# Pooled maps in two row blocks, with the offset maps begun on the upper one

### What does this kernel compute?

```python
x = x + L0(_gn(x))          # deformed image, depthwise 3x3, 1x1 product
x = x + L1(_gn(x))          # below
x = x + L2(_gn(x))          # 3x3 convolution with binarized weights
x = x + L3(_gn(x))          # strip attention

def L1(x):                  # x: (B, 128, 32, 32)
    xp = reduce_window(x, add, 3x3, pad 1) / 9.0
    offset = conv2d(xp, off_w, off_b, 1, 1)               # 18 maps, 3x3 taps
    mask = 2.0 * sigmoid(conv2d(xp, mod_w, mod_b, 1, 1))  # 9 maps
    return deform_conv2d(xp, offset, mask, w, b)
```

### Which lines change?

`pool_rows` makes rows 0 to 16 in four steps and then rows 17 to 31 in four more, with a semaphore for each block. A new `pooled_parts` waits for the upper block ahead of the first tap and for the lower block ahead of the tenth, for both images. For image 0, 5 of the 10 products of `conv0(1, ...)` now stand ahead of the offset maps and 5 behind the doubled offsets. ScalarE's strip copy still waits for the lower block.

```diff
@@ -615,6 +616,13 @@
                     last.then_inc(parts_product, 1)
 
 
+            def pooled_parts(s):
+
+                pe.wait_ge(pooled_upper, since(pooled_upper, s + 1))
+                offset_parts(2 + s, img[s], w1off,
+                             {(1, 0): lambda: pe.wait_ge(pooled_ready, since(pooled_ready, s + 1))})
+
+
             def offsets(n, parts, m):
                 s = n % 2
                 table = tab[:, T_SEL:T_SEL + m]
@@ -894,15 +902,13 @@
             def layer1_start():
                 composed_weights()
                 whole = conv0_steps(1)
-                conv0(1, 0, whole - 3)
-
-                pe.wait_ge(pooled_ready, since(pooled_ready, 1))
-                offset_parts(2, img[0], w1off)
+                conv0(1, 0, whole - 5)
+                pooled_parts(0)
                 blocks(0, range(2))
                 offsets(2, 2, 27)
                 blocks(0, range(2, 4))
                 doubles(0)
-                conv0(1, whole - 3, whole)
+                conv0(1, whole - 5, whole)
                 blocks(0, range(4, TILES))
 
 
@@ -946,15 +952,9 @@
                         doubles(1)
 
 
-                    def second_parts():
-
-                        pe.wait_ge(pooled_ready, since(pooled_ready, 2))
-                        offset_parts(3, img[1], w1off)
-
-
                     pe.wait_ge(q_smp_sb, since(q_smp_sb, STEPS * s + THREE))
                     if s == 0:
-                        hooks = {(1, 0): lower_half, (1, 2): second_parts, (1, 4): second_offsets,
+                        hooks = {(1, 0): lower_half, (1, 2): lambda: pooled_parts(1), (1, 4): second_offsets,
                                  (1, 5): lambda: blocks(1, (2, 3)), (1, 6): lambda: blocks(1, (4, 5)),
                                  (1, 7): lambda: blocks(1, (6, 7))}
                         if not general:
@@ -1662,17 +1662,17 @@
                     own.step(ins)
 
 
-            def pool_rows(s, part):
+            def pool_rows(s, half, part):
                 if part == 0:
 
                     dve.wait_ge(xn_ready, since(xn_ready, nth(("L1A", "L1B")[s])))
                 else:
                     own.settle()
-                ins = pool_step(v_, s, part, 0, H)
+                ins = pool_step(v_, s, part, *((0, 17), (17, H))[half])
                 if part < 3:
                     own.step(ins)
                 else:
-                    ins.then_inc(pooled_ready, 1)
+                    ins.then_inc((pooled_upper, pooled_ready)[half], 1)
 
 
             def residual0():
@@ -1941,8 +1941,9 @@
 
                 affine_scale("L1A")
                 depthwise(1, 0)
-                for part in range(4):
-                    pool_rows(0, part)
+                for half in range(2):
+                    for part in range(4):
+                        pool_rows(0, half, part)
                 for n in range(1, K9 - PE_TAPS[1]):
                     depthwise(1, n)
                 for s in range(2):
@@ -2043,8 +2044,9 @@
                             stats("L1B")
                             affine("L1B")
                     if s == 0:
-                        for part in range(4):
-                            pool_rows(1, part)
+                        for half in range(2):
+                            for part in range(4):
+                                pool_rows(1, half, part)
                         binary_weights()
                 residual1(0, nothing if general else keep_flag)
 
```

More of the change, by code:

```diff
@@ L89 @@
     (2, "blended distances_ready doubled_ready dw0_ready l3_ah l3_at l3_csig l3_csum l3_csums l3_halo l3_maps "
-        "l3_scaled l3_sum l3_wss mask_doubled middle_copied pads_zero pooled_ready prep strip8_ready "
-        "unsigned_ready w0_ready weights_ready wide_ready"),
+        "l3_scaled l3_sum l3_wss mask_doubled middle_copied pads_zero pooled_ready pooled_upper prep "
+        "strip8_ready unsigned_ready w0_ready weights_ready wide_ready"),
     (3, "folded"),
@@ L294, in conv_preact_kernel @@
         pooled_ready = sem("pooled_ready")
+        pooled_upper = sem("pooled_upper")
         strips_ready = sem("strips_ready")
```

### Where does the old version spend its time?

The page is one execution under the profiler, slowest core; times in us unless marked ns, Lnnn a source line. Parts: engine busy times, 40 slices in busy tenths (PEclk is TensorE's granted clock), DMA queues, the critical chain, the costliest instruction groups (busy, mean ns, idle before and its releaser), DMA issues.

```text
span 231.0 us, 2734 instructions; the slowest of 8 cores (211.2 to 231.0 us)
## 1 busy us (share of the span) xinstructions
PE 213.5 (92%) x1012; PEld 124.0 (54%) x1012; DVE 165.3 (72%) x319; ACT 94.9 (41%) x157; POOL 11.9 (5%) x20
## 2 busy tenths in 40 slices
PE   0699998999999899999999999999999999999992
PEld 0435684484286785425769644488873344344330
DVE  2355367688928993892799547569967888988993
ACT  2057764162426983114559602011023436454620
POOL 8000000000000000004000000000001000000000
PEclk9999999999888888888888888888888888888899
DMA  5992000000000000000000000000000000000013
GB/s 131 279 320 105 0 1 0 0 4 0 3 0 0 0 3 0 0 0 3 0 0 4 0 3 3 0 3 0 0 0 1 0 1 0 3 0 0 6 43 138
DMA packets 3491, 6.09 MB, mean 26 GB/s; under 512 B 848, under 2 KB 1808, under 8 KB 3472
## 3 DMA queue, kind: packets, MB, share of 16 engines
q1 hardware_dynamic: 3472, 5.85, 8.1%
HBM read 4.80 MB, written 1.05 MB: 25 GB/s over the span
## 4 chain that ended last, share of the span: by engine, by line
PE 74%; DVE 11%; ACT 9%; DMA 3%; issue 2%; SPq 0%; DVEq 0%; ACTq 0%
PE psO L649 17%; PE psN L1011 11%; PE psO L1034 6%; PE psN L823 5%; PE psO L613 4%; PE psN L613 4%; PE psN L805 4%; ACT samp L1151 4%; PE psN L784 4%; DMA tab<-in_tab 3%; DVE xc L1658 3%; PE psO L718 3%; PE psN L737 3%; PE psM L626 3%; PE psN L847 2%
## 5 line engine op out<-in xcount | busy, mean ns | idle before, releaser
L649 PE MATMUL psO<-samp,w 128*128 128x512 f32 x72 | 40.0, 707 | 0.0
L649 PEld LDWEIGHTS psO<-samp,w 128*128 128x128 f32 x72 | 15.2, 222 | 17.7 <-issue 16.9
L1361 ACT ACTIVATE samp<-psN,vec 128x512 f32<-128x512 f32 x20 | 13.8, 688 | 13.3 <-PE psN L1011 13.0
L784 PE MATMUL psN<-GQt,xq 64*128 64x144 f32 x192 | 18.2, 331 | 1.0 <-DVE GQt L2010 0.7
L784 PEld LDWEIGHTS psN<-GQt,xq 64*128 64x128 f32 x192 | 15.2, 217 | 3.6 <-issue 1.6
L1151 ACT ACTIVATE samp<-psN 128x576 f32<-128x576 f32 x24 | 15.2, 653 | 4.0 <-PE psN L784 3.8
L849 PE MATMUL psN<-img,w 128*128 128x512 f32 x28 | 13.3, 614 | 0.2 <-DVE img L1874 0.2
L573 POOL TENSOR_TENSOR gst<-gst,neg_half 128x1 f32<-128x1 f32 x8 | 4.8, 604 | 151.0 <-DVE gst L1517 151.0
L596 PE MATMUL psN<-tab 128*128 128x288 f32 (+1 forms) x10 | 5.0, 644 | 8.0 <-DMA tab<-in_tab 8.0
L2010 DVE STREAM_TRANSPOSE GQt<-GTs 128x576 f32<-128x576 f32 x16 | 12.1, 766 | 0.1
L2030 DVE TENSOR_TENSOR GTs<-hf 128x576 f32<-128x576 f32 x16 | 11.5, 731 | 0.1
(11 more groups left out here) (228 smaller groups left out, 395.0 us busy)
## 6 DMA issues: line engine op xcount, KB each, us to landing
w<-in_w SPq DMA_DIRECT2D x2, 576.0 KB, 7.6
out<-yout SPq DMA_DIRECT2D x4, 256.0 KB, 2.3
x2p<-in_r SPq DMA_DIRECT2D x1, 576.0 KB, 8.6
xin<-in_x SPq DMA_DIRECT2D x2, 256.0 KB, 3.7
xin<-in_x SPq DMA_DIRECT2D x1, 512.0 KB, 7.2
tab<-in_tab SPq DMA_DIRECT2D x1, 430.0 KB, 5.9
kh_w<-in_kh SPq DMA_DIRECT2D x1, 320.0 KB, 7.1
kv_w<-in_kv SPq DMA_DIRECT2D x1, 320.0 KB, 7.3
```

The lines of the kernel that those rows point to most:

```text
L649: last = mm(dst[:, h, :], wgt[:, k, :], rhs(h, k), start=(k == 0), stop=(k == K9 - 1))
L784: last = mm(pair(s, u)[:, g, :].rearrange("p (k r c) -> p k r c", k=K9, c=SW)[:, :, :, cols], xQ[rows, t, a, e, :], w[rows, e, :, :, cols] ...
L1361: nc.scalar.activation(out, bank(m)[0:out.shape[0]], fn, **kw).then_inc(l3_act, 1)
```

### How fast was the old version?

| what | value |
|---|---|
| device time, median of 3 runs (lowest to highest) | 234.4 us (233.8 to 234.42) |
| profiled execution: its time / span of its slowest core | 232.75 us / 231.0 us |
| spans of the 8 cores | 211.2 to 231.0 us |
| TensorE matmul busy | 213.5 us, 92% of the span |
| VectorE busy | 165.3 us, 72% |
| ScalarE busy | 94.9 us, 41% |
| image 1: end of its pooling / start of its offset maps | 98.38 us / 99.92 us |
| chain that ended last, by engine | PE 74%, DVE 11%, ACT 9%, DMA 3% |

### Faster or slower?

The kernel now needs 7.9% less time.

| | before | after |
|---|---|---|
| device time, median | 234.41 us | 216.1 us |
| its executions | 233.8, 234.4, 234.42, 234.62 | 215.13, 216.0, 216.2, 232.81 |
| ratio, the execution of 232.81 us left out | | 0.921 (95%: 0.9156 to 0.9265) |
| profiled execution: time / span | 232.75 / 231.0 us | 216.0 / 214.2 us |

What follows compares the result with a forecast made beforehand. The prediction took TensorE to bound the kernel here; plus 0.2 to 0.5 us for its longer chain and minus 0.3 for the masking step came to about nothing, so it forecast 234.4 us, between 233.5 and 235.2.

Steps and rivals of the forecast that it cites:

- because the clock has fallen by then: Two tap products moved behind the doubled offsets in TensorE's chain: claimed to cost 1.11 us each at the fallen clock.
- Pooling: VectorE's pooling in two blocks: upper 17 rows end near 57.2 instead of 59.24, lower 15 near 60.1.
- TensorE's wait ahead of the maps: After five tap products, done by 57.05, TensorE was to wait 0.2 us before the offset maps.
- Its wait within the maps for the lower block: After the first nine taps of the maps (about 2.4 us), TensorE was to wait about 0.4 us for the lower rows.
- TensorE's chain up to the last block transposes of image 0: TensorE's chain was to get 0.2 us longer, and up to 0.3 us more for the dearer products.
- VectorE's earlier hats: VectorE's hat work was to come about 2 us sooner, mostly without use, its second group waiting for ScalarE's hats.
- The masking step done in advance: VectorE's masking step behind the second group of hats, 0.35 us, could be done in advance; counted as minus 0.3.
- Nothing changed for image 1: For image 1 TensorE comes after the pooling (99.92 against 98.38 us), so no change was expected there.
- up to 0.3 us more for the dearer products: Addition to TensorE's chain for the two moved products, on top of the 0.2 us lengthening.
- the slower case of 235.3 us: Strongest way to another result: lower wait grows to 0.6 us, masking step gains nothing; slower by over 0.3%: chance 0.22.

### Why was the prediction wrong?

**The main cause.** Before the change two cores ran at a granted TensorE clock of 0.81 from 58.7 to about 218.7 us and ended at 230.7 and 231.0 us, while the other six, in the same execution, ended at 211.2 to 214.4. After it all eight ended at 211.4 to 214.2. In the profiled executions that is 16.8 us of span (231.0 to 214.2); the medians are 18.3 us apart, because the four timed executions of before took 1.1 to 1.9 us more than the profiled one. The work itself got shorter by 0.9 us: on a core at full clock in both profiles, from the first tap product of image 1 to the end, 160.4 us became 159.5; two timed comparisons of the changed kernel with the one before, at full clock, gave ratios of 0.9969 (0.9935 to 1.0003) and 1.0021 (0.9969 to 1.0074), which don't tell it from zero.

**The step that failed** is a half sentence: the two products moved behind the doubled offsets would cost 1.11 us each "because the clock has fallen by then". The fall was read off the trace as a fixed condition of the chip. It was an event, in two cores of eight. In the one trace that has it, it came within 0.1 us of the moment at which one of the two began the offset maps, the very start that the change moves. The sum thus kept the two cores that set the time at 0.81 after the change too; in the profile after it, the mean clock of every core was 0.986 or more. The six cores at 1.000 or close to it stood in the same profile, and the spans of 211.2 to 231.0 us in the table. They should have given the forecast a second case: the same kernel at full clock, near 216 us (the longest of the six spans, 214.4, and the 1.75 us by which the profiled time exceeds its span).

**Does the change govern the event?** Yes, as far as counts on three chips show. An execution counts as fallen when some pair of cores has a mean clock near 0.87. On the third chip, where it came most, the kernel before fell in 15 of 23 executions and the changed kernel, in turn with it, in 0 of 12, which chance alone would give about 1.5 times in 10,000; on the first it was 6 of 23 and 0 of 12. It isn't certain in the kernel before (1 of 23 on the second chip), and not excluded in the changed one (1 of its first 4). A later and shorter fall, with two cores near a mean of 0.945 and 219 to 221 us, came in 3 of 12 executions of the changed kernel on the first chip, so the change does not keep every fall away. The size of the gain is in part luck of the chip: medians of all executions were 220.25 against 215.83 us on the first chip and 232.46 against 215.78 on the third. On the second, where the kernel before had 216.93, the change was not run; there was little to take away.

**By what.** Three explanations were tried and fell. Filling TensorE's 0.40 us stop ahead of the maps left 8 of 12 executions lowered (third chip). Holding ScalarE's copy of the pooled map into strips back until the upper nine taps of the maps were done left 3 of 8 (second chip). Splitting the pooling but beginning the maps only when both blocks are there left 4 of 7 (third chip). The two kernels without an early fall in their counts (0 of 24 for the change apart from its first four, 0 of 13 for the split with the two products left in place) begin the maps 2.66 and 1.07 us before VectorE ends the pooling. This points to the start of the maps together with the end of pooling, but does not show it. The split with the products left in place ran only on the first chip, beside 6 of 23, where 0 of 13 can be chance (about once in 20 times). On the third chip the change differs from the split with late maps by the moved products as well; moving these alone, on the first chip, left 1 of 6. Why that moment would lower the clock isn't shown either. Each counted from its own start, core 0 fell near 58.73 and core 1 near 58.94 us (estimates from the share of 0.81 in their slices of 0.2 us), and core 1 only began its maps at 59.29: it fell in its stop, so the fall on core 1 can't come from its own maps, and the two fell as a pair. Whether VectorE's next step matters, which begins at the end of pooling too, wasn't tried.

The Trainium skill ("TensorE: Matmul & The Clock Gate", section "Seeing it yourself") tells of a peak-current limiter that takes a die to 13/16 of the clock once three of its cores run dense matmuls, and holds it while the load lasts. The level agrees (0.81). Two things differ here, and the measurement decides: cores 2 and 3 of the same die kept 1.000, and 42 of 79 executions of the kernel before, busy on all eight cores, had no fall, early or late. How it ends stays open: the level rose near 218.7 us with TensorE still working (5.55 of the next 6 us), but the other six cores had ended at 211.2 to 214.4 us of their own time by then.

**The other steps,** judged on the core that had full clock in both profiles:

- Pooling: upper block forecast to end 3.1 us after the start of pooling, lower 6.0; measured 3.09 and 5.80.
- TensorE's wait ahead of the maps: forecast 0.2 us; measured 0.1.
- Its wait within the maps for the lower block: forecast 0.4; measured 0.9 (5.47 us from the first tap to the next work, where 4.56 were needed): mis-sized.
- TensorE's chain up to the last block transposes of image 0: forecast longer by 0.2 to 0.5; measured 0.6 (19.08 us from the first tap product, 18.47 before).
- VectorE's earlier hats (the interpolation weights) "mostly without use": wrong at full clock. TensorE is then faster and had stood 0.95, 0.74 and 0.57 us in the interpolation products of image 0; after, 0, 0.25 and 0.58 (0.34 + 0.24). The first transposed weights came at 72.02 in place of 73.23. The profile puts the wait of 0.95 down to ScalarE's copies (end 73.26); but after the change the same products began at 72.84, with these copies running until 73.68, so it was for the weights.
- The masking step done in advance, minus 0.3: it was (75.27), and the second group of hats then waited for ScalarE, as forecast (0.74 us, until 76.42). Before, at full clock, VectorE only reached that step at 76.47, when ScalarE's hats were there already (75.95). In both kernels TensorE stands for the first weights of this group; its products began 26.03 us after the first tap product in place of 26.48. This is what turned the loss of 0.6 into a gain of 0.45 by the next convolution, and ScalarE is why it wasn't more: the first weights of the first group had come 1.15 us sooner (20.13 and 21.28).
- Nothing changed for image 1: also wrong at full clock, where its maps had waited 0.21 us for the pooling, and no longer do.

The sum had two slips of its own, which changed little. The 1.11 us a product already holds the lowered clock, which "up to 0.3 us more for the dearer products" counts again. And the slower case of 235.3 us is more than its terms give (234.4 + 0.5 + 0.2 is 235.1).

**The two parts.** At full clock the split of the pooling, with the two products left in place, was the better half: ratio 0.9942 (0.9907 to 0.9978) to the kernel before. Moving the two products without the split made it slower, 1.0131 (1.0041 to 1.0222): TensorE stood still for 2.16 us and then, on seven of the eight cores, ran for part of the maps at 1.2 GHz. With the split, the move adds waits (0.9 us within the maps) that the split alone doesn't have.

### What carries over to other kernels?

Look at the granted clock and span of every core before any sum of durations: if the slowest core runs at a lower clock than its neighbours (0.87 against 0.99 to 1.00 in the mean here), the time may be set by that, and a forecast needs a case with and a case without it. When a small edit moves a time far more than its work, count executions by clock in turn with the old kernel, on more than one chip, before crediting the edit's work. And find at which instruction the clock fell: the moment may be one that the edit moves.

### What did the runs show of the hardware that wasn't expected?

- The 0.81 level comes in pairs of cores (0 and 1, 2 and 3, 4 and 5, 6 and 7), one pair or several in an execution, and the pair of the early fall differs by chip: mostly 0 and 1 on one, 2 and 3 on another, 4 to 7 on the third.
- It stayed for some 160 us in the one trace that has it, and the rate of the early fall differs by chip for the same kernel: 6 of 23, 1 of 23, 24 of 33.
- A stop of TensorE of 2.16 us, with the two products moved alone, was followed by 1.2 GHz on seven of eight cores (the eighth, with the same stop, kept 1.00); a stop of 0.40 us in the kernel before and of 1.15 us in the split with late maps, in the same place, was not.
